# Counting edges with the sources folded into three digits of one sum

**Trace summary.** How to read it: one execution, slowest core, us unless ns; L and a number is a source line. 1 busy time by engine, 2 the same in 40 slices (tenths; PEclk the granted TensorE clock), 3 DMA queues, 4 the chain that set the end, 5 groups by cost and what they waited for, 6 DMA issues and landing times.

```text
span 1482.2 us, 23945 instructions
## 1 busy us (share of the span) xinstructions
PE 1387.9 (94%) x9364; PEld 811.8 (55%) x9364; DVE 936.3 (63%) x1428; ACT 568.3 (38%) x1032; POOL 396.8 (27%) x204
## 2 busy tenths in 40 slices
PE   5999999999999995999999999978998999999998
PEld 3555999633323233555554444545455677777775
DVE  5964998687887878621221224254116899999995
ACT  5112898544344435001100120134004566566564
POOL 0000000445555553662464454455000000000000
PEclk9999999999999996999999999988999999999999
DMA  7569999211001113002201112216207766777740
GB/s 214 182 196 324 336 336 291 32 3 2 2 2 2 3 2 94 2 6 83 58 2 3 2 2 62 41 3 137 77 0 167 157 152 165 174 175 176 177 105 22
DMA packets 103929, 147.11 MB, mean 99 GB/s; under 512 B 72984, under 2 KB 73614, under 8 KB 101296
## 3 DMA queue, kind: packets, MB, share of 16 engines
q1 hardware_dynamic: 32911, 144.35, 35.6%
q0 software_dynamic: 70720, 1.06, 4.8%
q10 hardware_dynamic: 195, 0.27, 0.1%
HBM read 86.24 MB, written 59.05 MB: 98 GB/s over the span
## 4 chain that ended last, share of the span: by engine, by line
PE 84%; DVE 7%; DMA 3%; ACT 2%; issue 2%; SPq 1%; PEld 0%; PEldq 0%; ACTq 0%; DVEq 0%
PE ps L379 21%; PE ps L448 13%; PE ps L720 8%; PE ps L1481 6%; PE ps L1511 6%; PE ps L831 6%; PE ps L1496 5%; PE ps L817 5%; PE ps L1207 5%; PE ps L843 3%; DMA mem<-edge_masks 2%; PE ps L1535 2%; DVE mem L969 1%; DVE mem L184 1%; DMA mem<-in_wk 1%
## 5 line engine op out<-in xcount | busy, mean ns | idle before, releaser
L618 POOL DMA_INDIRECT edge_weights<-mem x170 | 371.5, 2185 | 630.6 <-DMA edge_weights<-mem 630.4
L379 PE MATMUL ps<-mem 128*128 128x417 f32 (+2 forms) x816 | 314.0, 545 | 5.1 <-DMA mem<-in_wk 3.1
L379 PEld LDWEIGHTS ps<-mem 128*128 128x128 f32 (+1 forms) x816 | 155.5, 192 | 155.0 <-issue 151.6
L448 PE MATMUL ps<-mem 125*128 125x417 bf16 (+1 forms) x1080 | 203.3, 350 | 4.5 <-issue 1.8
L1612 DVE SCALAR_TENSOR_TENSOR mem<-mem 125x1250 f32<-125x1250 f32 x80 | 194.8, 2444 | 11.5 <-ACT mem L1561 9.4
L448 PEld LDWEIGHTS ps<-mem 125*128 125x128 bf16 x1080 | 104.9, 97 | 103.0 <-issue 8.1
L1561 ACT ACTIVATE mem<-mem 125x1250 f32<-125x1250 f32 x80 | 107.5, 1344 | 126.2 <-DVE mem L1600 126.1
L917 ACT ACTIVATE mem<-ps 125x834 f32<-125x834 f32 (+1 forms) x120 | 98.4, 862 | 101.2 <-PE ps L817 101.2
L969 DVE TENSOR_TENSOR mem<-mem 125x834 f32<-125x834 f32 (+1 forms) x120 | 123.4, 1028 | 4.1
L720 PE MATMUL ps<-mem 125*125 125x125 bf16 x2100 | 123.8, 221 | 0.3 <-ACT mem L686 0.3
L720 PEld LDWEIGHTS ps<-mem 125*125 125x125 bf16 x2100 | 123.1, 138 | 1.6 <-ACT mem L686 0.6
(11 more groups left out here) (151 smaller groups left out, 1213.7 us busy)
## 6 DMA issues: line engine op xcount, KB each, us to landing
edge_weights<-mem SPq DMA_DIRECT2D x12, 4072.0 KB, 45.4
mem<-edge_weights SPq DMA_DIRECT2D x10, 4375.0 KB
mem<-edge_keys_row SPq DMA_DIRECT2D x10, 1062.5 KB, 6.1
mem<-edge_weights SPq DMA_DIRECT2D x10, 507.8 KB
mem<-in_x SPq DMA_DIRECT2D x10, 448.0 KB
edge_masks<-mem SPq DMA_DIRECT2D x10, 305.2 KB
mem<-edge_masks SPq DMA_DIRECT2D x10, 273.4 KB
edge_weights<-mem POOLq DMA_INDIRECT x170, 3.6
```

The costliest lines, as they stand in the source:

```text
L379: last = nc.tensor.matmul(bank(u)[:, 0:right.shape[-1]], left, right, start=(j == 0), stop=(j == len(pairs) - 1))
L448: last = nc.tensor.matmul(ps[:, u % 8, 0:cn], left, cpart(counts[:, i, c0:c0 + cn]), start=(n == 0 and i == 0), stop=(n == len(passes) - 1 ...
L618: pool.indirect_dma_start(table, bass.IndirectOffsetOnAxis(ap=widx[:, t:t + 1], axis=0), wsum[:, t, :], None, compute_op=ALU.add).then_inc ...
```

**Starting point.**

- time, median of 3 runs: 1486.02 us (1485.26 to 1487.38)
- profiled execution: 1483.96 us, span 1482.2 us
- TensorE (PE) busy: 1387.9 us, 94%
- weight loads (PEld) busy: 811.8 us, 55%
- VectorE (DVE) busy: 936.3 us, 63%
- ScalarE (ACT) busy: 568.3 us, 38%
- GpSimd (POOL) busy: 396.8 us, 27%
- counting products, L720: 2100, 123.8 us
- rows of sources, L666: 210, 109.2 us

**Task.**

```
h = relu(layernorm(x))
Q, K, V = h @ Wq, h @ Wk, h @ Wv                      # 8 heads of 64
score = exp(clip(einsum(K[src], Q[dst]) * scale, -5, 5))
wV = segment_sum(V[src] * score, dst);  Z = segment_sum(score, dst)
x = x + batchnorm(h + wV / (Z + 1e-6))
# layers 2 and 3 sum x[src] over dst (the same counts); layer 4 has a weight per edge:
# exp(edge_attr), summed over equal edges and scattered into a table of all pairs
```

**Modification.** Source s is written as 500k + r with k = 0, 1, 2. A row has 500 elements instead of 1250 and holds 1, 256 or 65536 at r, so that one sum carries three counts as bytes; four products a tile replace ten. ScalarE turns the sum into whole numbers and stores the three bytes apart. Going by tiles, the row of sources is made once a tile (170 rows) and not once a window and tile (210); there are ten buffers for sources and sixteen for targets, and one target in three is ScalarE's. A tile with an edge repeated 12 times falls back to the old products, as edges outside their band do. Eight of the ten V units go behind the windows' ends, the sums of equal edges come every two units and not three, and attention's waits for the counts are split by windows.

```diff
+            nc.vector.tensor_scalar(e_lo, e_srcf, float(FOLD), None, ALU.is_ge).then_inc(s_fold, 1)
+            nc.vector.tensor_scalar(e_digit, e_srcf, 2.0 * FOLD, 65280.0, ALU.is_ge, ALU.mult).then_inc(s_fold, 1)
...
+            nc.vector.scalar_tensor_tensor(out=e_lo, in0=e_src, scalar=-float(FOLD), in1=e_srcf,
+                                           op0=ALU.mult, op1=ALU.add).then_inc(s_fold, 1)
...
+            for u in range(24):
                 if u == 12:
                     pe.wait_ge(s_w[0], 16)
-                if u >= 5 and (u - 5) % 3 == 0 and (u - 5) // 3 < BATCHES:
-                    sum_equal_edges((u - 5) // 3)
+                if u >= 5 and (u - 5) % 2 == 0 and (u - 5) // 2 < BATCHES - 1:
+                    sum_equal_edges((u - 5) // 2)
+                qkv0[0](pe, only=u)
+            pe.wait_ge(s_w[2], 16)
+            v_unit(pe, 0)
+            pe.wait_ge(s_outside, 4)
+            nc.tensor.matmul(ps[0:1, 7, 0:1], e_outside, ones[0:B, 0:1], start=True, stop=True).then_inc(s_outsum, 1)
+            sum_equal_edges(BATCHES - 1)
+            v_unit(pe, 1)
...
+        def make_onehots(dve):
+            for p, (t, wd) in enumerate(passes):
+                if p == 0 or passes[p - 1][0] != t:
+                    if t >= SRC_SLOTS:
+                        dve.wait_ge(s_ohfree, tile_passes[t - SRC_SLOTS])
+                    nc.vector.tensor_scalar(onehot_src[:, t % SRC_SLOTS, :], e_iota[:, 0:FOLD], e_lo[:, t:t + 1],
+                                            e_digit[:, t:t + 1], ALU.is_equal, ALU.mult).then_inc(s_oh, 1)
+                if not targets_by_act(p):
+                    if p >= DST_SLOTS:
+                        dve.wait_ge(s_ohfree, p - DST_SLOTS + 1)
+                    nc.vector.tensor_scalar(onehot_dst[:, p % DST_SLOTS, 0:B], e_iota[:, wd * B:(wd + 1) * B], e_dst[:, t:t + 1],
+                                            None, ALU.is_equal).then_inc(s_oh, 1)
+
+        def make_targets(act):
+            made = 0
+            for p, (t, wd) in enumerate(passes):
+                if targets_by_act(p):
+                    made += 1
+                    row = onehot_dst[:, p % DST_SLOTS, 0:B]
+                    if p >= DST_SLOTS:
+                        act.wait_ge(s_ohfree, p - DST_SLOTS + 1)
+                    nc.scalar.activation(row, e_iota[:, wd * B:(wd + 1) * B], ACT.Square, bias=e_neg[:, t:t + 1]).then_inc(s_square, 1)
+                    act.wait_ge(s_square, made)
+                    nc.scalar.activation(row, row, ACT.Relu, bias=ones[0:B, 0:1], scale=-1.0).then_inc(s_dst, 1)
+                if p - 6 in last_pass[:-1]:
+                    j = last_pass.index(p - 6)
+                    store_folded(act, j)
+                    if j + 2 < NB:
+                        qkv0[1](act, only=24 + j + 2)
+            store_folded(act, NB - 1)
+
+        def store_folded(act, wd):
+
+            act.wait_ge(s_cw, wd + 1)
+            whole = folded[wd % 2].bitcast(I32)
+            nc.scalar.activation(whole, ps[0:B, 6 + wd % 2, 0:FOLD], ACT.Copy).then_inc(s_cint, 1)
+            act.wait_ge(s_cint, wd + 1)
+            digits = folded[wd % 2].bitcast(U8).rearrange("p (i b d) -> p i b d", b=B, d=4)
+            for d, (b0, nb) in enumerate(blocks_of):
+                last = nc.scalar.activation(counts[:, b0:b0 + nb, wd * B:(wd + 1) * B], digits[:, 0:nb, :, d], ACT.Copy)
+            last.then_inc(s_cev, 1)
+
+        def count_windows(pe):
+            for p, (t, wd) in enumerate(passes):
+                bank = 6 + wd % 2
+                if p == first_pass[wd]:
+                    if wd >= 2:
+                        pe.wait_ge(s_cev, wd - 1)
+                    nc.tensor.matmul(ps[0:B, bank, 0:FOLD], zero_bf[:, 0:B], zero_bf[:, 0:FOLD], start=True, stop=False)
+                pe.wait_ge(s_oh, sources_and_targets(p))
+                if targets_by_act(p):
+                    pe.wait_ge(s_dst, sum(targets_by_act(q) for q in range(p + 1)))
+                for b in range(FOLD // B):
+                    last = nc.tensor.matmul(ps[0:B, bank, b * B:(b + 1) * B], onehot_src[:, t % SRC_SLOTS, b * B:(b + 1) * B],
+                                            onehot_dst[:, p % DST_SLOTS, 0:B], start=False, stop=False, skip_group_check=True)
+                last.then_inc(s_ohfree, 1)
+                if p == last_pass[wd]:
+                    nc.tensor.matmul(ps[0:B, bank, 0:FOLD], zero_bf[:, 0:B], zero_bf[:, 0:FOLD],
+                                     start=False, stop=True).then_inc(s_cw, 1)
+                    if wd + 2 < NB:
+                        v_unit(pe, wd + 2)
...
-            pe.wait_ge(s_cev, NB)
+            pe.wait_ge(qkv0[3]["a"], 34)
             scores(0)
             scores(1)
+            pe.wait_ge(s_cev, 4)
             degrees(0, False)
-            degrees(1, False)
...
                 if g == 0 and i == 1:
+                    pe.wait_ge(s_cev, NB)
+                    degrees(1, False)
+                if g == 0 and i == 3:
                     pe.wait_ge(s_degc, 1)
                     degrees(2, False)
...
+                if g < 3 and i == 0:
+                    dve.wait_ge(s_cev, (4, 7, NB)[c])
```

More of the change, by code:

```diff
@@ L35 @@
 I32 = mybir.dt.int32
+U8 = mybir.dt.uint8
 N = 1250
@@ L58 @@
 BAND_MARGIN = 2
-UNROLL = {BAND: 7, TILES: 5}
-SLOTS = max(UNROLL.values())
+FOLD = 4 * B
+TWINS = 12
+UNROLL = 5
 class Mem:
@@ L91, with edge_windows, windows_of_tiles @@
     assert xb + D <= ident
-def edge_windows(banded):
-    if not banded:
-        return [(0, TILES)] * NB
+def edge_windows():
     return [(min(max(w * TILES // NB - BAND_MARGIN, 0), TILES - BAND), BAND) for w in range(NB)]
+def windows_of_tiles():
+    return [[w for w, (first, count) in enumerate(edge_windows()) if first <= t < first + count] for t in range(TILES)]
 def tile_bounds():
-    over = [[w for w, (first, count) in enumerate(edge_windows(True)) if first <= t < first + count]
-            for t in range(TILES)]
+    over = windows_of_tiles()
     return [[o[0] * B for o in over], [(o[-1] + 1) * B for o in over]]
@@ L240, in graph_kernel @@
         s_key = sem("edge_keys")
+        s_fold = sem("folded_sources")
         s_exp = sem("edge_weights_ready")
@@ L260, in graph_kernel @@
         assert E + 12 * TILES + 2 + 8 * B + 64 + N // 2 <= Mem.pad
-        e_neg = e_bounds
+        e_neg = view(E + 10 * TILES, TILES, p=B)
+        e_lo = view(E, TILES, p=B)
+        e_digit = view(E + TILES, TILES, p=B)
         e_outside = view(s0 + 194, 1, p=B)
+        e_twins = view(s0 + 196, 1, p=B)
         outside = view(s0 + 195, 1, p=1).bitcast(I32)
@@ L342, in ln0_vector @@
                                            in1=e_rowkey[:, 3, :], op0=ALU.mult, op1=ALU.add).then_inc(s_key, 1)
+            nc.vector.tensor_scalar(e_lo, e_srcf, float(FOLD), None, ALU.is_ge).then_inc(s_fold, 1)
+            nc.vector.tensor_scalar(e_digit, e_srcf, 2.0 * FOLD, 65280.0, ALU.is_ge, ALU.mult).then_inc(s_fold, 1)
+            dve.wait_ge(s_fold, 2)
+            nc.vector.scalar_tensor_tensor(out=e_digit, in0=e_lo, scalar=255.0, in1=e_digit,
+                                           op0=ALU.mult, op1=ALU.add).then_inc(s_fold, 1)
+            nc.vector.scalar_tensor_tensor(out=e_src, in0=e_srcf, scalar=2.0 * FOLD, in1=e_lo,
+                                           op0=ALU.is_ge, op1=ALU.add).then_inc(s_fold, 1)
+            dve.wait_ge(s_fold, 4)
+            nc.vector.tensor_scalar(e_digit, e_digit, 1.0, None, ALU.add).then_inc(s_fold, 1)
+            nc.vector.scalar_tensor_tensor(out=e_lo, in0=e_src, scalar=-float(FOLD), in1=e_srcf,
+                                           op0=ALU.mult, op1=ALU.add).then_inc(s_fold, 1)
         def ln0_tensor(pe):
@@ L370, in bank, with pe_ @@
                 return ps[0:units[u][0][0].shape[-1], first_bank + u % banks, :]
-            def pe_(pe, before=None):
+            def pe_(pe, before=None, only=None):
                 for u, pairs in enumerate(units):
+                    if only is not None and u != only:
+                        continue
                     if before:
@@ L383, in run, with go @@
             def run(letter):
-                def go(eng):
+                def go(eng, only=None):
                     for u in range(len(units)):
-                        if engine_of(u) == letter:
+                        if engine_of(u) == letter and only in (None, u):
                             eng.wait_ge(ready, u + 1)
@@ L504, in graph_kernel @@
             "weight_parts", "same_key", "same_before", "rank", "weights_summed", "weights_stored", "index_steps"))
+        s_flag = sem("twins_counted")
         BATCHES = TILES // BATCH
@@ L522, in qkv0_sync, with v_unit @@
                 sp.dma_start(rows[:, n % 2, :, :].rearrange("p a b -> p (a b)"), flat.to_broadcast([128, BATCH * B])).then_inc(s_rows[n % 2], 16)
+        def v_unit(pe, j):
+            qkv0[0](pe, only=24 + j)
         def qkv0_tensor(pe):
@@ L527, in sum_equal_edges @@
```

(112 more changed lines are left out.)

**Forecast.** TensorE was taken to bound the kernel from about 26 to 277 us, VectorE the changed counting (105 us). Attention about 55 us earlier, with about 4 us given back, led to 1435 us, range 1417 to 1459.

**After the run.** Change in run time: -4.1%.

The changed kernel took 1427.97 us (median of four runs, 1423.21 to 1429.1) against 1486.57 us beside it, a ratio of 0.9593 with a 95% interval of 0.9577 to 0.9609. Both are faster; why they differ by 22 us turned out to be the main question.

A forecast was written before the change was run, and what follows sets the result against it.

The forecast's parts named there:

- TensorE would lose most of its counting products: Counting: products fall from 210 to 84 a window, about 51 us of TensorE in all.
- VectorE, then ScalarE, would limit the counting at 105 us: Counting: VectorE needs about 101 us with gaps, ScalarE about 100 us; 105 us taken for the stage.
- the 87 us of TensorE's work: Counting: 51 us of products, 28 us of V units and 8 us of openings and closings on TensorE.
- 350 and 254 ns a row: VectorE in the counting: 170 rows of 500 at about 350 ns, 140 of 125 at 254 ns; 95 us.
- ScalarE's term: Counting: 70 targets of about 0.85 us, ten stores of about 2.2 us, V stores and some waiting; about 100 us.
- Eight V units (28 us) moved into the counting would cost nothing there, as the rows limit it: Counting: eight V units, 28 us, move into it; TensorE then needs some 87 us, and VectorE becomes the limit.
- Counting would begin near 114 us: Start of the counting: near 114 us instead of 142, with an end near 219.
- the 7.2 us between two sums of equal edges: Before the counting: sums come every two units, about 7.2 us apart, which VectorE can just follow.
- Attention near 222 us, 55 us earlier: After the counting: attention starts near 222 us instead of 277, about 55 us less on the path.
- Zeroing done 15 to 20 us earlier, and 4 us given back at the third layer's loads: Table zeroing before the scatters: some 15 to 20 us earlier, not 55; third layer's loads give back about 4 us.
- The strongest way to a slower time, a folded row of 700 ns: Counting: folded row loses VectorE's fast form, some 700 ns; counting lasts 160 us, time about 1492 us; slower: chance 0.03.

**Why the prediction held, and where its steps missed.**

The forecast was 1435 us within 1417 to 1459, faster; 1427.97 us was measured, and 1450.41 us on a second measurement. The time fell within the range, but two steps of the sum missed in opposite directions, and one of them missed what sets the end. That the total came so near is in part luck.

**The main cause.** The kernel is faster because TensorE reaches attention 73 us earlier (203.9 against 277.0 us). How much of it arrives is set by another chain, which the change hardly touches: zeroing layer 4's table of weights by DMA, 170 scatters into it on GpSimd one after the other, saving rows, layer 4. Before, that chain had over 30 us to spare (108.8 us from the last scatter's start to layer 4's first scores, where 73 to 78 suffice); the change uses up that slack, and from there the end follows the scattering. Layer 4's scores in the kernel before, where the last scatter started at 1013.9 us (duration ns min/median/max, first and last start):

```profile
L1481 PE MATMUL ps<-mem x480: 507/510/899, 1122.7 to 1457.9; 64*125 64x417 f32 x160
```

The scatters and layer 4's scores in the changed kernel's second trace:

```profile
L654 POOL DMA_INDIRECT edge_weights<-mem x170: 1984/1992/8029, 264.6 to 1013.3; - x170
...
L1565 PE MATMUL ps<-mem x480: 507/510/898, 1090.8 to 1425.4; 64*125 64x417 f32 x160
```

The gain can be added up from there. In the second trace the last scatter started 0.6 us earlier than before and 108.8 - 77.5 = 31 us of slack went: 32 us, and the span fell by 32.5. In the first it started 24.5 us earlier and 35 us of slack went: 60 us, and the span fell by 60.7.

Runs with small edits to the changed kernel bear this out. With the zeroing issued 12.6 us later and nothing else changed the kernel took 1459.05 us, against 1450.41 unchanged. GpSimd makes ten additions among its scatters, VectorE's masks wait for them, and copies that TensorE needs come after the masks. With the additions put after 78 scatters and not 90, and the last 20 scatters left out (so some weights are missing), the kernel took 1412.31 us, 74 us less than the kernel before. The first of these edits alone took 1456.99 us and the second alone 1444.15, since the other wait then bound: 37.2 us at the saved rows, or 32.5 us behind the masks.

**TensorE would lose most of its counting products: right.** 840 products in place of 2100. With the fold kept and all V units ahead of the counting again, attention started at 223.0 us, 54 us earlier than before.

**VectorE, then ScalarE, would limit the counting at 105 us: wrong.** The stage took 85 us (112.7 to 197.2), close to the 87 us of TensorE's work that the prediction had added up and set aside. TensorE waited for rows for only 2.8 us of it by the rows of waits, and by the distances between the products' starts some 4 us. The mis-sized term is VectorE's: 350 and 254 ns a row were added up with gaps to 101 us. A folded row does take 404 ns, more than that estimate, but rows overlap. VectorE's timeline in the changed kernel (start us, us):

```profile
143.12 0.25 DVE L706 TENSOR_SCALAR mem<-mem 125x125 bf16<-125x125 f16 x1
143.28 0.72 DVE L701 TENSOR_SCALAR mem<-mem 125x500 bf16<-125x500 f16 x2
143.92 0.25 DVE L706 TENSOR_SCALAR mem<-mem 125x125 bf16<-125x125 f16 x1
144.08 0.40 DVE L701 TENSOR_SCALAR mem<-mem 125x500 bf16<-125x500 f16 x1
144.40 0.25 DVE L706 TENSOR_SCALAR mem<-mem 125x125 bf16<-125x125 f16 x1
```

Two rows of 500 span 0.72 us and the next starts 0.64 after the first; so a row of 500 holds VectorE for 0.32 us and a target for 0.16. That makes 170 x 0.32 + 140 x 0.16 = 77 us, and VectorE was busy for 76.6 of the 84.5 us from 112.7. The Trainium skill's page "VectorE: DVE Perf Modes", section "The DRAIN you can't avoid", speaks of a pipeline flush between operations and adds that a next operation that isn't held starts earlier. By this trace the latter is the case here, some 80 ns before the row in front ends. ScalarE's term was too large as well: it was put at about 100 us, and ScalarE was busy for 71 of those 84.5 us and waited for TensorE's products for 15.

**Eight V units (28 us) moved into the counting would cost nothing there, as the rows limit it: right in part.** TensorE's 85 us and VectorE's 77 lie close together. With the V units ahead, the 840 products alone took 74.5 us, at VectorE's pace, and attention started 19 us later; so 19 of the 28 us are saved. Where the scattering didn't limit, having them ahead cost 19.5 us (1431.79 against 1412.31 us); where it did, nothing (1451.26 against 1450.41 us).

**Counting would begin near 114 us: right** (112.7), though the 7.2 us between two sums of equal edges was a slip: two units of 2.83 us and a sum of 0.95 make 6.6. **Attention near 222 us, 55 us earlier: wrong by 18 us** (203.9), by the term of VectorE above; it would have been still more without the 6.2 us in which TensorE stood still between the counting and attention (last section).

**Zeroing done 15 to 20 us earlier, and 4 us given back at the third layer's loads: wrong, and the step that matters.** The zeroing was issued only 6.8 us earlier (86.6 against 93.4 us). It stands behind the loads of the key rows, and these behind VectorE's comparisons of keys. Before the change VectorE made its first comparisons at its own pace, 6.5 us a batch, and by 93.4 us it had waited for TensorE's sums three times (start us, us, and in brackets the idle time before):

```profile
71.29 0.58 DVE L569 TENSOR_REDUCE mem<-ps 125x136 f32<-125x408 f32 x1 [1.10 <-PE ps L535]
...
80.73 0.58 DVE L569 TENSOR_REDUCE mem<-ps 125x136 f32<-125x408 f32 x1 [2.86 <-PE ps L535]
...
90.17 0.58 DVE L569 TENSOR_REDUCE mem<-ps 125x136 f32<-125x408 f32 x1 [2.86 <-PE ps L535]
```

These 6.8 us were all that closer sums could save there. The first scatter came 11 us earlier in the first trace, and no earlier in the second (264.6 against 263.3). Some 12 and 41 us were given back by the traces, 14 and 36 by the median times. Most went not at later layers' loads but in layer 2, which the prediction left out: VectorE makes the masks only after GpSimd's additions, these come after the 90th scatter, and TensorE's transposes need copies that VectorE does after the masks. There TensorE's lead over the kernel before fell from 71.4 us to 61.7 in the first trace (start of the transposes, 730.8 against 659.4; next block, 804.3 against 742.6), and from 71.9 to 43.7 in the second. The sum came out 7 us from the first measurement because 18 us too little gained and 10 us too little given back (by the medians) partly cancel; at the second measurement 32 us too little was given back.

**The strongest way to a slower time, a folded row of 700 ns: did not come about** (404 ns, and the next can start after 320).

What stays open is why the zeroing took 165.5 us (issue at 86.6 to the first scatter at 252.1) in one trace of the same kernel and 177.5 us (87.1 to 264.6) in another, with 313 to 336 GB/s against 303 to 310 in the full slices of the page's row of rates; the scatters themselves then took 737.3 and 748.7 us. These two differences make up the 24 us between the ends of the scattering; the traced executions lie 28 us apart, and the medians 22. It goes by measurement and not by execution: all four times of the first lie from 1423.21 to 1429.1 us, and all four of the second from 1448.71 to 1451.45. In the traces of the six edited kernels the zeroing took 172.7 to 178.5 us.

**What to carry to other kernels.**

Before a stage is shortened, read how much slack each other chain has at the place where it rejoins: here the last scatter's start against the first product behind it (108.8 us, where about 75 turned out to suffice) says that some 30 us of a gain on TensorE can arrive, and more only as far as the scattering ends earlier. Where two waits on the same slow chain lie behind one another, fixing either alone can show nothing; try both together once. And take an engine's cost in a run of short operations from the distance between their starts in the timeline (320 ns here), not from their mean durations (404 ns).

**What the runs showed of the hardware that was not expected.**

Between the counting and attention TensorE stood still for 6.2 us in the changed kernel, with no wait that the trace names, and for 6.0 to 7.5 us in every other trace of a kernel with the fold. Before it was 2.0 us, put down to ScalarE's stores, and the zeroing was done by then. The stretches around it in the changed kernel's first trace (us, busy us of PE, PEld, DVE, ACT, POOL, granted clock, DMA share, GB/s):

```profile
197.00:200.00 3.00, 0.67 (x8) 0.37 (x6) 0.00 (x0) 2.02 (x4) 0.00 (x0) 1.00 0.98 314
200.00:204.00 4.00, 0.12 (x2) 0.13 (x2) 0.00 (x0) 0.00 (x0) 0.00 (x0) 0.62 1.01 335
204.00:206.00 2.00, 2.00 (x6) 1.04 (x8) 0.00 (x0) 0.32 (x1) 0.00 (x0) 0.50 1.04 344
206.00:208.00 2.00, 2.00 (x8) 0.52 (x5) 1.39 (x2) 1.41 (x2) 0.00 (x0) 0.55 1.03 409
208.00:210.00 2.00, 2.00 (x12) 0.97 (x11) 1.77 (x3) 0.52 (x1) 0.00 (x0) 1.00 1.01 381
```

All five engines are idle from 200 to 203.9 us while the DMA engines are full of the zeroing. The clock falls to half, 1.2 of 2.4 GHz, during the pause and is back at full by 208 us; attention's first products took up to 1056 ns, against a median of 510. The Trainium skill's page "Runtime: NRT & Kernel Launch", section "Instruction fetch mechanics", says that a taken branch to a page of code not yet loaded waits for a DMA to fetch it. In this case's trace one packet moves on each of two instruction queues in that stretch. The counting stands in one half of an if and an else, so it ends with a jump over the other half. That the jump waits for code, and that the full DMA engines make this slow, is an inference, and no run here tried it.
